# Where the softmax sums of the first attention are formed, and where its normalization stands

### Which function is being tuned?

```python
h = jnp.concatenate([x, latents], axis=1)
q = (latents @ q_w + q_b).reshape(b, k_len, NH, DH)
kv = (h @ kv_w + kv_b).reshape(b, p + k_len, NH, DH, 2)
kmat, v = (kv[..., 0], kv[..., 1])
attn = jnp.einsum('bkhd,bnhd->bhkn', q, kmat) / DH
attn = jnp.where(full_mask[:, None, None, :], attn, -jnp.inf)
attn = jax.nn.softmax(attn.astype(jnp.float32), axis=-1)
attn_out = jnp.einsum('bhkn,bnhd->bkhd', attn, v).reshape(b, k_len, H)
attn_out = attn_out @ out_w + out_b + residual
```

### Which lines change?

The additions leave VectorE and GpSimd, with their semaphores. The matmul with ones runs over all four key tiles and accumulates in PSUM. It follows directly on the last value matmuls (ST piece 1), not on ST piece 3. N moves from the end of the step to the place after K, ahead of ST piece 3 and M. The rest of the order stays.

```diff
@@ -134,11 +134,6 @@
         st_filled = sem("st_filled")
         exp_done = sem("exp_done")
         av_done = sem("av_done")
-        outs_done = sem("outs_done")
-        half_added = sem("half_added")
-        half_added_pool = sem("half_added_pool")
-        added = sem("added")
-        added_pool = sem("added_pool")
         recip_done = sem("recip_done")
         o_scaled = sem("o_scaled")
         o_hi = sem("o_hi")
@@ -165,7 +160,7 @@
             for j in range(HPG):
                 out += [("ST", lu, j)]
                 if not (first and lu == 0):
-                    out += [("AV", lu - 1, x) for x in ((0,), (1,), (), (2,))[j]]
+                    out += [("AV", lu - 1, x) for x in ((0,), (1, 2), (), ())[j]]
                 if j < 2 and g == 1 and not (first and b == 0):
                     out += [("OUT", b - 1, j)]
                 if j == 3 and lu + 1 < units:
@@ -175,10 +170,9 @@
                 u, part = lu + 1 + (j + 1) // HPG, (j + 1) % HPG
                 if u < units:
                     out += [("S", u, part)]
-                out += [("ADD", lu - 1, 0)] * (j == 1 and not (first and lu == 0))
                 out += [("Q", lu + AHEAD, 0)] * (j == 1 and project)
                 out += [("K", lu + AHEAD, 0)] * (j == 2 and project)
-            out += [("N", lu - 1, 0)] * (not (first and lu == 0))
+                out += [("N", lu - 1, 0)] * (j == 2 and not (first and lu == 0))
             out += [("STACK", lu + AHEAD, 0)] * project
             if g == 0:
                 out += [("HT", b + 1, 2), ("HT", b + 1, 3)] * more
@@ -208,8 +202,8 @@
         N0 = n1 - PER_TURN
         turn, _ = counted([s for lu in range(TURN) for s in step(lu, False, False)], N0)
         last_turn, _ = counted([s for lu in range(TURN) for s in step(lu, False, True)]
-                               + [("AV", TURN - 1, 0), ("AV", TURN - 1, 1), ("ADD", TURN - 1, 0),
-                                  ("AV", TURN - 1, 2)] + [("N", TURN - 1, 0)]
+                               + [("AV", TURN - 1, 0), ("AV", TURN - 1, 1), ("AV", TURN - 1, 2)]
+                               + [("N", TURN - 1, 0)]
                                + [("OUT", 1, 0), ("OUT", 1, 1)], N0)
 
         def walk(eng, stage_of, before=prologue):
@@ -232,17 +226,6 @@
                 for r, src in enumerate((srcA, srcB, srcC)):
                     eng.dma_start(QKS[r * D:(r + 1) * D, u % RING, j, :].bitcast(F32),
                                   src[rows, :].bitcast(F32)).then_inc(stack_loaded[u % RING], 16)
-
-        def add_up(eng, t, lv, heads, half, done):
-
-            first = t * (2 * TURN) + 2 * lv
-            for step_sem, before, n in ((half, None, 2 * LAT), (done, half, LAT)):
-                for k, j in enumerate(heads):
-                    head = (HPG * lv + j) % PT_HEADS
-                    if before is not None:
-                        eng.wait_ge(before, first + k + 1)
-                    eng.tensor_tensor(PT[:, head, 0:n], PT[:, head, 0:n], PT[:, head, n:2 * n],
-                                      ALU.add).then_inc(step_sem, 1)
 
         def staged(m):
             return stagew[:, m, :].rearrange("p (t n) -> p t n", t=FT)
@@ -339,11 +322,7 @@
                             pe.wait_ge(o_scaled, t * TURN + lv + 1)
                             if isinstance(t, int) and t * TURN + lv == 0:
                                 pe.wait_ge(ones_ready, 1)
-                        if x == 2:
-                            pe.wait_ge(added, t * (2 * TURN) + 2 * (lv + 1))
-                            pe.wait_ge(added_pool, t * (2 * TURN) + 2 * (lv + 1))
-
-                        for kt in ((0, 1), (2, 3), (0,))[x]:
+                        for kt in ((0, 1), (2, 3), range(KT))[x]:
                             for j in range(HPG):
                                 rows = slice(j * D, (j + 1) * D)
                                 pt = PT[:, (HPG * lv + j) % PT_HEADS, kt * LAT:(kt + 1) * LAT]
@@ -354,9 +333,7 @@
                                                    skip_group_check=True)
                                 else:
                                     mm = pe.matmul(psum[rows, OBANK, LAT:2 * LAT], ones[:, :], pt,
-                                                   start=False, stop=True, skip_group_check=True)
-                        if x == 1:
-                            mm.then_inc(outs_done, 1)
+                                                   start=False, stop=(kt == KT - 1), skip_group_check=True)
                         if x == 2:
                             mm.then_inc(av_done, 1)
                     if kind == "OUT":
@@ -453,9 +430,6 @@
                             dve.wait_ge(max_loaded, t * (16 * TURN) + 16 * lv)
                         dve.tensor_scalar(mrow[:, :], psum[0:HPG, bank, 0:LAT], -1.0, None,
                                           ALU.mult).then_inc(gen_released, 1)
-                    if kind == "ADD":
-                        dve.wait_ge(outs_done, t * TURN + lv + 1)
-                        add_up(dve, t, lv, (0, 1), half_added, added)
                     if kind == "N":
                         dve.wait_ge(av_done, t * TURN + lv + 1 + 2)
                         dve.wait_ge(o_lo, t * TURN + lv + 1)
@@ -512,9 +486,6 @@
                             pool.wait_ge(mask_stored, 16 * HPG)
                         pool.dma_start(QKS[96:97, slot, :, LAT:QK].bitcast(F32),
                                        mask_d[t * 2 + b]).then_inc(mask_loaded[slot], 16)
-                    if kind == "ADD":
-                        pool.wait_ge(outs_done, t * TURN + lv + 1)
-                        add_up(pool, t, lv, (2, 3), half_added_pool, added_pool)
                     if kind == "XB":
                         if isinstance(t, int) and t == 0 and lv == 0:
                             pool.wait_ge(bo_loaded, 16)
```

### What does the profiler show before the change?

The page is one execution under the profiler, slowest core; times in us unless marked ns, Lnnn a source line. Parts: engine busy times, 40 slices in busy tenths (PEclk is TensorE's granted clock), DMA queues, the critical chain, the costliest instruction groups (busy, mean ns, idle before and its releaser), DMA issues. The chain is left out here.

```text
span 1606.8 us, 23607 instructions
## 1 busy us (share of the span) xinstructions
PE 1424.1 (89%) x7712; PEld 987.0 (61%) x7712; DVE 963.4 (60%) x1494; ACT 664.0 (41%) x1190; POOL 548.3 (34%) x613
## 2 busy tenths in 40 slices
PE   5898988989898873699999999579999999999993
PEld 3676766767676642578888888445555555555542
DVE  5587877778787853432322321357777677776770
ACT  3333333333333320443222322226666666666672
POOL 3233533344353322361101010241634444435444
PEclk9899999999999976799999999769999999999997
DMA  5433334333343311521002010253343434533321
GB/s 182 103 102 87 101 102 110 104 87 90 93 107 87 90 40 55 174 79 67 12 1 79 0 53 0 79 93 67 81 104 77 110 82 86 118 79 86 63 63 52
DMA packets 73497, 130.35 MB, mean 81 GB/s; under 512 B 19848, under 2 KB 25616, under 8 KB 73392
## 3 DMA queue, kind: packets, MB, share of 16 engines
q1 hardware_dynamic: 65552, 122.37, 30.1%
q0 software_dynamic: 7168, 5.26, 1.3%
q10 hardware_dynamic: 672, 1.38, 0.5%
HBM read 52.45 MB, written 13.17 MB: 41 GB/s over the span
## 5 line engine op out<-in xcount | busy, mean ns | idle before, releaser
L1309 DVE TENSOR_REDUCE a_mx<-ps 128x1 f32<-128x512 f32 x512 | 321.4, 679 | 79.3 <-PE ps L1174 75.4
L1258 ACT ACTIVATE a_PT<-ps 128x512 f32<-128x512 f32 x512 | 273.3, 600 | 144.7 <-PE ps L1200 144.3
L244 POOL TENSOR_TENSOR a_PT<-a_PT 128x256 f32<-128x256 f32 (+1 forms) x128 | 148.9, 1192 | 296.0 <-PE ps L352 296.0
L841 DVE TENSOR_TENSOR m_g_lo<-m_g,m_g_hi 128x512 fp32r<-128x512 f32 x64 | 47.3, 740 | 265.9 <-ACT m_g_hi L787 265.3
L1200 PE MATMUL ps<-a_QKS 97*128 97x512 f32 x512 | 177.1, 416 | 9.7 <-ACT a_PT L1258 8.5
L1174 PE MATMUL ps<-a_QKS 96*128 96x512 f32 x512 | 177.0, 429 | 9.5 <-issue 8.7
L448 DVE TENSOR_REDUCE a_mx<-ps 128x1 f32<-128x512 f32 x256 | 163.2, 679 | 33.1 <-PE ps L305 32.8
L404 ACT ACTIVATE a_PT<-ps 128x512 f32<-128x512 f32 x256 | 137.9, 594 | 76.9 <-PE ps L332 75.2
L1174 PEld LDWEIGHTS ps<-a_QKS 96*128 96x128 f32 x512 | 92.8, 196 | 80.8 <-DVE a_mx L1309 43.2
L1200 PEld LDWEIGHTS ps<-a_QKS 97*128 97x128 f32 x512 | 93.2, 191 | 76.2 <-ACT a_PT L1258 60.0
L1212 PE MATMUL ps<-a_PT,a_V 128*32 128x512 f32 x1024 | 137.9, 611 | 0.9 <-ACT a_PT L1258 0.9
(11 more groups left out here) (141 smaller groups left out, 2641.9 us busy)
## 6 DMA issues: line engine op xcount, KB each, us to landing
a_QKS<-a_srcA SPq DMA_DIRECT2D x126, 96.0 KB, 2.2
a_QKS<-a_srcB SPq DMA_DIRECT2D x126, 96.0 KB, 2.2
a_QKS<-a_srcC SPq DMA_DIRECT2D x126, 96.0 KB, 2.2
a_stage<-hT SPq DMA_DIRECT2D x32, 256.0 KB, 2.8
m_stage<-w SPq DMA_DIRECT2D x16, 512.0 KB, 4.5
a_QKS<-a_srcA SPq DMA_DIRECT2D x124, 64.0 KB, 2.4
a_QKS<-a_srcB SPq DMA_DIRECT2D x124, 64.0 KB, 2.4
a_QKS<-a_srcC SPq DMA_DIRECT2D x124, 64.0 KB, 2.4
```

The costliest lines, as they stand in the source:

```text
L244: eng.tensor_tensor(PT[:, head, 0:n], PT[:, head, 0:n], PT[:, head, n:2 * n], ALU.add).then_inc(step_sem, 1)
L1258: act.activation(PT[:, x, k * L:(k + 1) * L], psum[:, s % ST_BANKS, :], ACT.Exp, scale=SCALE).then_inc(exp_done, 1)
L1309: dve.tensor_reduce(mx[:, q, x // 2:x // 2 + 1], psum[:, GEN[(n + k) % len(GEN)], :], AX_X, ALU.max).then_inc(gen_released, 1)
```

### How fast was the old version?

| what | before |
|---|---|
| time, median of 3 | 1608.34 us |
| span of the profiled execution | 1606.8 us |
| TensorE matmul busy in the span | 1424.1 us (89%) |
| VectorE, ScalarE, GpSimd busy | 963.4, 664.0, 548.3 us |
| 260 to 310 us: TensorE, VectorE, GpSimd busy | 44.77, 39.22, 18.91 us of 50 |
| granted TensorE clock, 260 to 310 us | 0.93 of full |
| granted clock, ten windows of 50 us from 60 to 560 us | 0.93 in seven, 1.00 in three |
| a product of 12 matmuls of 128x512 (K, from 289.50 us) | 2.9 us |
| additions on VectorE, all | 117.4 us, 128 of them, mean 975 ns |

### What did the forecast say?

The prediction took TensorE as the bound in the first attention; +44 - 31 - 4 + 82 = +91 us gave 1699 us, taken as 1690 us for some better overlap, range 1652 to 1722 us.

### What happened to the run time?

New time over old: 1.0477, so slower.

The changed kernel takes 1685.08 us, the median of 4 runs (1682.35 to 1691.03), against 1608.42 us for the kernel before: a ratio of 1.0477, 95% interval 1.0456 to 1.0497. It is slower by 76.7 us, nearly all of it in the first attention: the first transpose of the MLP starts at 728.0 us in the trace and started at 654.3 us before, 73.7 us earlier. (The first attention's last matmul ran at 631 us before and runs at 705 us now; it takes longer than the 590 us named above.)

What follows compares the result with a forecast made beforehand.

Steps and rivals of the forecast that it cites:

- Three more sets of four ones matmuls per unit: On TensorE in the first attention: 0.43 us per set over 32 units, 41 us, about 44 us at clock 0.93.
- longer gaps lower the clock: On TensorE: longer gaps may lower the clock more often, which would add time; no size given.
- The additions delay VectorE: In the first attention: without them two TensorE waits, for the scaling and for a reduction, go; 31 us saved.
- 4 us at the end: At the first attention's end: the wait for the last additions goes, giving about 4 us.
- The moved N delays each row of maxima by 3.3 us: On VectorE, N between K's low part and M: score matmuls wait longer, 82 us more over 8 batches.
- the main term: N's move on VectorE in the first attention: later rows of maxima make the score matmuls wait, 82 us more.
- The sum itself: Whole kernel: +44 - 31 - 4 + 82 = +91 us, or 1699 us.
- the 9 us taken off it for overlap: Whole kernel: some overlap was expected to be better than the count, so 1690 us was taken, not 1699 us.

### Why was the prediction right?

The forecast was 1690 us, the time is 1685.08. The main cause of the loss is that N, the normalization of the unit before, stands on VectorE ahead of the instruction that negates the row of maxima, while the scores of the next unit wait for that row. Moving N alone by one place, behind the maxima, took the changed kernel from 1685.08 to 1605.9 us; 61.8 of these 79.2 us are TensorE's wait for the row's DMA (84.8 against 23.0 us; it was 18.4 us in the kernel before). Making N's reciprocal 1.40 us shorter, at its place, gave 30.6 us and cut the longest of those waits from 5.8 to 4.4 us. With N back at its old place, at the end of the step, the kernel took 1630.34 us, so the rest of the change costs 20.9 us by itself; only with N just behind the maxima is the whole as fast as the kernel before (1605.9 against 1608.7 us).

A ladder of kernels adds up to the whole. Each difference is against the row above and holds for that order of the steps (the three sets, for one, cost 25.9 us when taken from the changed kernel). Median times:

| step | us | difference |
|---|---|---|
| before | 1609.4 | |
| additions taken away, one set of ones matmuls | 1582.5 | -26.9 |
| three more sets, behind the last scores | 1612.8 | +30.3 |
| all four sets two score pieces earlier | 1630.3 | +17.5 |
| N ahead of the maxima (the changed kernel) | 1685.1 | +54.7 |

Step by step:

- *Three more sets of four ones matmuls per unit cost 0.43 us each, 41 to 44 us in all, and no wait hides them.* The price of a set was right: (1.91 - 0.61) / 3 = 0.43 us in the trace. The term was too large: with one set in place of four the changed kernel got 25.9 us faster, and in the old order the three sets cost 30.3 us. No wait on the maxima absorbed them (81.9 us with one set, 84.8 with four). TensorE's clock moved against them: the mean granted clock was 0.933 with one set and 0.945 with four, which is (1 - clock) x span of 111.0 and 92.4 us, or up to 18.6 us of slow clock that the denser stream did not have. What made the chip grant more clock was not tested apart. That longer gaps lower the clock, which the prediction held possible, shows behind the gaps of 5.7 us; the mean over the whole kernel rose all the same, from 0.936 to 0.945.
- *The additions delay VectorE, and so lengthen two waits of TensorE, that of the first value matmuls for the scaling of the unit before and that of the transpose of the maxima: 31 us, and 4 us at the end.* With the additions alone taken away the kernel gained 26.9 us, less than these 35, and one cause was wrong. The wait of the transpose fell (15.5 to 4.4 us), and the waits for additions near the end gave 14.3 us and not 4, a figure that no row had shown. But the value matmuls' wait for the scaling did not belong to the additions: it was 20.4 us with them gone, and 17.2 us with the ones matmuls early and N last. It vanished in the changed kernel because N stands earlier. I had read a wait on VectorE as a wait for VectorE's load, where its order decided.
- *The moved N delays each row of maxima by 3.3 us: gaps of 5.6, 2.8, 0.9 and 2.8 us after g = 0, 1, 2, 3, or 82 us more.* The mechanism held, the size did not follow from its own terms. The wait after g = 0 was 1.8 us before, and 1.8 + 3.3 is 5.1 us, not 5.6; less one value product of 2.9 us that is 2.2 us after g = 1 and g = 3, and nothing after g = 2. So counted, the step gives 62 us more. The trace has 5.5 to 5.8 us after g = 0, mostly 2.2 to 2.4 us after g = 1 and g = 3 (once 2.7, once 3.9), no wait for the row after g = 2 but one of 0.5 us for a PSUM bank, and two of 4.4 and 4.8 us at the stage's end, where no projections are left. In all the wait grew by 66.4 us, not 82. In time N's move cost less, 54.7 us, since it also ended the value matmuls' wait for the scaling (17.2 us with N last).
- *Left out: the place of the ones matmuls.* Set two score pieces earlier they cost 17.5 us with N last. The value product then waits for its PSUM bank (8.7 us, a wait that is absent with the ones matmuls late), and the clock's mean is 0.943 and not 0.950; the rest of the 17.5 us stays open.

So the main term carried the forecast, and the total came out near by luck: 44 us of matmuls were 30.3 on the ladder, 35 us of waits were 26.9, 82 us for N's move were 54.7, and 17.5 us were not foreseen. The sum itself gave 1699 us; the 9 us taken off it for overlap had no row behind them. Another explanation was that N anywhere ahead of the step's end costs time, because it holds back the reductions or the exponentials; the kernel with N just behind the maxima would then have taken 1645 us or more, and it took 1605.9.

The Trainium skill, "FP8 and Floating Point Precision", section "TensorE Precision Notes", says that true FP32 takes four passes through the array. An estimate by that page is 4 x 256 columns / 2.4 GHz = 0.427 us for a set of four matmuls, provided the four run side by side; this case's trace agrees, with 0.43 us.

### What carries over to other kernels?

Work moved within an in-order engine's queue is priced by what stands behind it: before moving a block of 3.3 us, look which of its successors feeds a DMA that the bottleneck waits for, and put it just behind that one. A wait that names an engine may be owed to the order of its queue and not to its load; taking load away leaves it (17.4 us before, 20.4 us after). Work saved on engines off the critical path is worth little more than the waits that it causes on the bottleneck: 264 us of busy time taken off two engines were worth 26.9 us, of which 22.4 were such waits, and the matmuls that replaced the work cost 30.3 us in the same order. And a block made shorter can run into another engine's work: with the reciprocal 1.40 us shorter, the last step of N met GpSimd's additions in one unit of four, and 24 waits fell by 1.0 us each.

### What did the runs show of the hardware?

- TensorE's granted clock fell to 1.2 GHz in each of the gaps of about 5.7 us: the 16 value matmul records behind them took 1.94 us against 1.07. Behind none of the changed kernel's 13 single gaps of 2.2 to 2.7 us did they take longer than 1.07 us; behind one of 3.90 us they took 1.61 us. In the kernel before, two gaps of 1.76 and 1.97 us with one burst of scores between gave 1.94 us as well: here two short gaps close together cost as much as the long one. The Trainium skill, "TensorE: Matmul & The Clock Gate", section "What's actually happening", says that a gate sets the clock to 1.2 or 2.4 GHz by how busy the array has been; by that rule a denser stream would be granted more clock, and the means here agree (0.945 with four sets, 0.933 with one).
- VectorE's and GpSimd's additions slowed each other. In the kernel before, two units:

```profile
283.99 3.93 POOL L244 TENSOR_TENSOR a_PT<-a_PT 128x512 f32<-128x512 f32 x4 [14.10 <-PE ps L352]
...
288.75 2.15 DVE L244 TENSOR_TENSOR a_PT<-a_PT 128x512 f32<-128x512 f32 x4
```

```profile
318.60 4.83 POOL L244 TENSOR_TENSOR a_PT<-a_PT 128x512 f32<-128x512 f32 x4 [10.40 <-PE ps L352]
...
320.16 4.09 DVE L244 TENSOR_TENSOR a_PT<-a_PT 128x512 f32<-128x512 f32 x4
```

The first two lines are one unit, the last two another. Apart they took 3.93 and 2.15 us, 6.08 in sum; overlapping they took 4.83 and 4.09 us, and 5.65 us from the first's start to the last's end: nearly nothing is won by the overlap. The Trainium skill, "SBUF — State Buffer", section "SBUF: two separate sides", says that a VectorE instruction with two SBUF inputs and a GpSimd instruction that reads SBUF exclude each other on a shared pair of ports; these durations agree.

- The reciprocal of 128x256 numbers takes 1748 ns, the product of the same size 424 ns, and one of 128x32 takes 348 ns: (1748 - 348) / 224 is 6.3 ns per column, the largest part of N.
